# A two-layer recurrent loop on one core: constant waits that TensorE takes back, and the leaky sum as one scan of pairs

## What was changed

The waits of TensorE's loop compare with constants, and a matmul takes the count back (`then_inc(..., -2)`), so that no register is computed in the turn. Several waits (for the seeds, for the sigmoid and tanh that read a bank) are gone, as others imply them. The order of the products within a step is changed: the first half of the keep gate's products stands ahead of the second half of the reset gate's, and four matmuls of input products stand between the two halves of the candidate. In the second layer, `leak * h + gate * x` is one scan over 64 pairs on VectorE; GpSimd's product is gone, and the first layer's output waits for that scan.

```diff
@@ sizes and tiles
-        gx = sb("gx", [P, HALVES, B])
-        leaked = sb("leaked", [P, 2, HALVES, B])
-        pre1 = sb("pre1", [P, 2, HALVES, B])
-        h1_f = sb("h1_f", [P, 2, HALVES, B])
+        zero_leak = sb("zero_leak", [P, HALVES, B, 2])
+        h1_gx = sb("h1_gx", [P, 2, HALVES, B, 2])
+        h1_pre = sb("h1_pre", [P, 2, HALVES, B, 2])
@@ gpsimd
-            pool.wait_ge(leak_done, 1)
-            pool.wait_ge(first_in, 16 * len(FIRST_LOADS))
-            pool.tensor_tensor(leaked[:, 0], leak[:], cond_f[:], ALU.mult).then_inc(leaked_done, 1)
             def turn(n):
                 for u in range(BODY):
                     s = n * BODY + u
-                    pool.wait_ge(h1_done, 2 * (s + 2 + LAG))
-                    pool.tensor_tensor(leaked[:, (u + 1) % 2], leak[:], h1_f[:, u % 2],
-                                       ALU.mult).then_inc(leaked_done, 1)
-                    pool.tensor_tensor(x2[:, :, :, s], x1_f[:, u % LOOP], h1_f[:, u % 2],
+                    pool.wait_ge(gate_pre, s + LAG + 2)
+                    pool.tensor_tensor(x2[:, :, :, s], x1_f[:, u % LOOP], h1_gx[:, u % 2, :, :, 0],
                                        ALU.add).then_inc(x2_done, 1)
@@ scalar
                 for m in range(HALVES):
                     if cands is not None:
                         act.wait_ge(cand_done, cands + m)
-                    act.activation(flat(pre_rh[par][m]), flat(seed_rh[:, m]), ACT.Copy).then_inc(rh_seeded, STEPS)
+                    act.activation(flat(pre_rh[par][m]), flat(seed_rh[:, m]), ACT.Copy).then_inc(seeded, 1)
 
             def seed_keep(par):
-                act.activation(flat(pre_z[par]), flat(seed_z[:]), ACT.Copy).then_inc(z_seeded, 2 * STEPS)
+                act.activation(flat(pre_z[par]), flat(seed_z[:]), ACT.Copy).then_inc(seeded, 1)
 
             def seed_gate(par):
-                act.activation(flat(pre_g[par]), flat(seed_g[:]), ACT.Copy).then_inc(g_seeded, 2 * STEPS)
+                act.activation(flat(pre_g[par]), flat(seed_g[:]), ACT.Copy).then_inc(seeded, 1)
...
-                act.activation(h1_f[:, at], pre1[:, at], ACT.Tanh).then_inc(h1_done, 2)
+                act.activation(h1_gx[:, at, :, :, 0], h1_pre[:, at, :, :, 1], ACT.Tanh).then_inc(h1_done, 1)
@@ vector
-                dve.wait_ge(h_done, 2 * t + 4)
+                if not first or u >= LAG:
+                    dve.wait_ge(pre1_done, t - LAG + 1)
+                else:
+                    dve.memset(idle[:, LAG + u:LAG + u + 1], 0.0).then_inc(scanned, 1)
+                    dve.wait_ge(scanned, u + 1)
                 dve.tensor_tensor(x1_f[:, u % LOOP], x_in[:, slot, u % SLOT], none_h[:, nxt, :, :, 1],
-                                  ALU.add).then_inc(x1_done, 2)
+                                  ALU.add).then_inc(x1_done, 1)
 
             def second_gated(n, u):
                 s = n * BODY + u - LAG
                 dve.wait_ge(gate_done, s + 1)
-                dve.tensor_tensor(gx[:], gate_f[:], x1_f[:, (u - LAG) % LOOP], ALU.mult).then_inc(gx_done, 1)
+                dve.tensor_tensor(h1_gx[:, (u - LAG - 1) % 2, :, :, 1], gate_f[:], x1_f[:, (u - LAG) % LOOP], ALU.mult).then_inc(gx_done, 1)
 
             def second_sum(n, u):
                 s, at = n * BODY + u - LAG, (u - LAG) % 2
                 dve.wait_ge(gx_done, s + 1)
-                dve.wait_ge(leaked_done, s + 1)
-                dve.tensor_tensor(pre1[:, at], gx[:], leaked[:, at], ALU.add).then_inc(pre1_done, 1)
+                flat = lambda w: w.rearrange("p h b a -> p (h b a)")
+                dve.tensor_tensor_scan(flat(h1_pre[:, at]), flat(zero_leak[:]), flat(h1_gx[:, 1 - at]),
+                                       0.0, ALU.mult, ALU.add).then_inc(pre1_done, 1)
@@ tensor
-            def first_gates(u, count, count_next, between=None):
+            def quarter(out, weights, moving, k, m, taken=None):
+                for j in range(SLABS):
+                    mm = pe.matmul(out[32 * j:32 * j + 32], weights(k, j, m), moving(k), start=False, stop=k == 1,
+                                   tile_position=(0, 32 * j), skip_group_check=True)
+                    if taken and j == 1:
+                        mm.then_inc(taken, -2)
+                return mm
+
+            def first_gates(u, late_keep=None):
                 par, v, now = u // STEPS, u % STEPS, (u + 1) % 2
                 state = lambda k: none_h[:, now, k, :, 1]
-
-                def state_ready(k):
-                    pe.wait_ge(h_done, count_next if k else count)
-                    if k == 0:
-                        pe.wait_ge(cand_done, count)
-
-                recur(lambda m: pre_rh[par][m][:, 0, v, :], w_r, state, ready=state_ready, done=r_pre)
-                mm = recur(lambda m: pre_z[par][:, m, v, :], w_z, state)
-                if between:
-                    mm = between()
+                reset = lambda k, m, **kw: quarter(pre_rh[par][m][:, 0, v, :], w_r, state, k, m, **kw)
+                keep = lambda k, m: quarter(pre_z[par][:, m, v, :], w_z, state, k, m)
+                pe.wait_ge(h_done, 1)
+                reset(0, 0)
+                keep(0, 0)
+                keep(0, 1)
+                pe.wait_ge(h_done, 2)
+                reset(1, 0, taken=h_done).then_inc(r_pre, 1)
+                reset(0, 1)
+                reset(1, 1).then_inc(r_pre, 1)
+                keep(1, 0)
+                mm = keep(1, 1)
+                if late_keep:
+                    mm = late_keep()
                 mm.then_inc(z_pre, 1)
 
-            def first_cand(u, count, count_next):
+            def second_gate(u, sums=None):
+                s = u - LAG
+                gate = lambda k, m: quarter(pre_g[(s // STEPS) % 2][:, m, s % STEPS, :], col(wh1),
+                                            lambda k: h1_gx[:, (s - 1) % 2, k, :, 0], k, m)
+                pe.wait_ge(h1_done, 1)
+                if sums:
+                    pe.wait_ge(pre1_done, sums)
+                gate(0, 0).then_inc(h1_done, -1)
+                gate(0, 1)
+                gate(1, 0)
+                gate(1, 1).then_inc(gate_pre, 1)
+
+            def first_cand(u, hole):
                 par, v = u // STEPS, u % STEPS
-
-                def reset_ready(k):
-                    pe.wait_ge(rh_done, count_next if k else count)
-                    if k == 0:
-                        pe.wait_ge(r_done, count_next)
-
-                recur(lambda m: pre_rh[par][m][:, 1, v, :], col(uh), lambda k: rh_f[:, k],
-                      ready=reset_ready, done=cand_pre)
-
-            def second_ahead(u, state_count, seed_count):
-                pe.wait_ge(x1_done, state_count)
-                pe.wait_ge(g_seeded, seed_count)
-                ahead_second((u - STEPS) % LOOP, ((u - STEPS) // STEPS) % 2)
-
-            def second_gate(u, count):
-                s = u - LAG
-                pe.wait_ge(h1_done, count)
-                recur(lambda m: pre_g[(s // STEPS) % 2][:, m, s % STEPS, :], col(wh1),
-                      lambda k: h1_f[:, (s - 1) % 2, k]).then_inc(gate_pre, 1)
-
-            def turn(count):
-
-                after = [count] + [pe.compute_val(count + 1)]
-                first_gates(0, after[0], after[1], between=lambda: ahead_first(0, 1, 1, (1,)))
-                second_gate(0, after[1])
-                after += [pe.compute_val(count + c) for c in range(2, 8)]
-                ahead_b = pe.compute_val(2 * count + 14)
-                first_cand(0, after[0], after[1])
-                second_ahead(0, after[1], after[3])
-                pe.wait_ge(ahead_loaded[1], ahead_b)
-                pe.wait_ge(rh_seeded, after[5])
-                ahead_first(1, 0, 0)
-                pe.wait_ge(rh_seeded, after[7])
+                cand = lambda k, m: quarter(pre_rh[par][m][:, 1, v, :], col(uh), lambda k: rh_f[:, k], k, m)
+                pe.wait_ge(rh_done, 1)
+                cand(0, 0)
+                hole()
+                pe.wait_ge(rh_done, 2)
+                cand(1, 0).then_inc(cand_pre, 1)
+                cand(0, 1).then_inc(rh_done, -2)
+                cand(1, 1).then_inc(cand_pre, 1)
+
+            def loaded(par, gate, m, parts):
+                pe.wait_ge(ahead_loaded[par], 16)
+                ahead_first(par, gate, m, parts).then_inc(ahead_loaded[par], -16)
+
+            def turn():
+                first_gates(0, late_keep=lambda: ahead_first(0, 1, 1, (1,)))
+                second_gate(0)
+                first_cand(0, hole=lambda: loaded(1, 0, 0, (0,)))
+                ahead_second(LOOP - STEPS, 1)
+                ahead_first(1, 0, 0, (1,))
                 ahead_first(1, 0, 1)
 
-                first_gates(1, after[2], after[3])
+                first_gates(1)
                 ahead_first(1, 2, 0, (0,))
-                second_gate(1, after[3])
-                seeds_a = [pe.compute_val(count + c) for c in (9, 11)]
-                ahead_a = pe.compute_val(2 * count + 30)
```

(87 more changed lines are left out.)

## The computation

```python
def step(h, xs):                       # first layer
    xzt, xrt, xht = xs
    z = jax.nn.sigmoid(xzt + h @ U_z + vz)
    r = jax.nn.sigmoid(xrt + h @ U_r + vr)
    hh = jnp.tanh(xht + r * h @ U + vh)
    h_new = (1.0 - z) * h + z * hh
    return (h_new, h_new)
...
leak = 1.0 - alpha
def step(h, z_t):                      # second layer, z_t = x + first layer
    gate = jax.nn.sigmoid(h @ Wh.T + z_t @ Wz.T + b)
    h_new = jnp.tanh(h * leak + gate * z_t)
    return (h_new, h_new)
```

## Baseline

| what | before |
|---|---|
| median of 3 runs | 1039.88 us (1037.74 to 1040.82) |
| the profiled execution: its time, its span | 1039.51 us, 1037.7 us |
| PE, PEld busy | 970.0 us (93%), 807.0 us (78%) |
| DVE, ACT, POOL busy | 789.4 us (76%), 622.4 us (60%), 256.3 us (25%) |
| between 400 and 500 us: PE, DVE, ACT busy | 96.01, 70.28, 75.58 us |
| same stretch: granted clock | 1.00 |
| second layer's sum (L577), duration of one | 0.20 us |
| GpSimd's product (L269), mean of 256 | 321 ns |

### Profiler output for the unedited kernel

The page is one execution under the profiler, slowest core; times in us unless marked ns, Lnnn a source line. Parts: engine busy times, 40 slices in busy tenths (PEclk is TensorE's granted clock), DMA queues, the critical chain, the costliest instruction groups (busy, mean ns, idle before and its releaser), DMA issues.

```text
span 1037.7 us, 115126 instructions
## 1 busy us (share of the span) xinstructions
PE 970.0 (93%) x50964; PEld 807.0 (78%) x50964; DVE 789.4 (76%) x2496; ACT 622.4 (60%) x2795; POOL 256.3 (25%) x647
## 2 busy tenths in 40 slices
PE   5799999999999999999999998969999999999987
PEld 5699999999999999999999997436666655665655
DVE  2366767766667667766767675799999999999994
ACT  2577777777777777777777775324444444434440
POOL 0022222222222222222222222224223223222220
PEclk8899999999999999999999999979999999999999
DMA  5122321310100101101001001100001000001001
GB/s 208 51 82 68 104 81 57 108 32 25 33 23 25 33 25 27 31 23 35 23 25 33 25 23 32 26 1 24 23 23 45 23 23 23 23 23 41 27 23 41
DMA packets 38295, 42.02 MB, mean 40 GB/s; under 512 B 5120, under 2 KB 31232, under 8 KB 37120
## 3 DMA queue, kind: packets, MB, share of 16 engines
q1 hardware_dynamic: 36832, 40.55, 12.6%
q10 hardware_dynamic: 1440, 1.18, 0.4%
HBM read 32.80 MB, written 8.91 MB: 40 GB/s over the span
## 4 chain that ended last, share of the span: by engine, by line
PE 56%; DVE 31%; issue 8%; ACT 2%; DMA 1%; DVEq 1%; ACTq 0%; POOL 0%; POOLq 0%
PE bank L686 33%; PE bank L697 20%; DVE arena L613 10%; DVE wx L625 4%; DVE cx L629 4%; DVE cx L638 2%; DVE cx L642 2%; DVE none_h L555 2%; DVE wx L611 2%; DVE cx L634 2%; DVE y L653 2%; ACT cand_kept L373 1%; DMA bias<-in_bias 1%; PE bank L866 1%; PE bank L840 1%
## 5 line engine op out<-in xcount | busy, mean ns | idle before, releaser
L697 PE MATMUL bank<-x_ahead,wx 128*32 128x64 f32 x12376 | 291.1, 222 | 3.7 <-ACT bank L337 3.0
L686 PE MATMUL bank<-none_h,urz 128*32 128x32 f32 x16384 | 213.5, 200 | 21.3 <-DVE none_h L555 16.9
L697 PEld LDWEIGHTS bank<-x_ahead,wx 128*32 128x32 f32 x12376 | 220.5, 111 | 4.0 <-DMA x_ahead<-in_x 3.1
L686 PEld LDWEIGHTS bank<-none_h,urz 128*32 128x32 f32 x16384 | 191.7, 110 | 31.7 <-DVE none_h L555 25.2
L269 POOL TENSOR_TENSOR leaked<-leak,h_f 128x64 f32<-128x64 f32 x256 | 82.3, 321 | 487.0 <-ACT h_f L384 487.0
L543 DVE TENSOR_TENSOR rh_f<-r_f,none_h 128x32 f32<-128x32 f32 x512 | 112.9, 258 | 110.2 <-ACT r_f L364 110.2
L866 PE MATMUL bank<-x,wl 128*128 (+1 forms) x384 | 179.5, 607 | 0.9 <-DVE rank_rows L592 0.9
L424 ACT ACTIVATE arena<-bank,bl 128x512 f32<-128x512 f32 x96 | 66.0, 687 | 157.6 <-PE bank L866 157.6
L555 DVE TENSOR_TENSOR_SCAN none_h<-zero_z,cand_kept 128x64 f32<-128x64 f32 x512 | 121.4, 279 | 35.3 <-ACT cand_kept L373 17.6
L686 PE MATMUL bank<-rh_f,uh 128*32 128x32 f32 x8192 | 124.3, 199 | 11.2 <-DVE rh_f L543 3.5
L866 PEld LDWEIGHTS bank<-x,wl 128*128 128x128 f32 x384 | 71.5, 192 | 81.2 <-issue 79.7
(11 more groups left out here) (83 smaller groups left out, 1377.6 us busy)
## 6 DMA issues: line engine op xcount, KB each, us to landing
x_in<-in_x SPq DMA_DIRECT2D x34, 256.0 KB, 2.7
x_ahead<-in_x SPq DMA_DIRECT2D x130, 64.0 KB, 1.8
arena<-in_w SPq DMA_DIRECT2D x8, 1024.0 KB, 5.2
out<-y SPq DMA_DIRECT2D x32, 256.0 KB, 2.5
rank_rows<-in_bias_rows SPq DMA_DIRECT2D x1, 1024.0 KB, 4.9
arena<-scratch SPq DMA_DIRECT2D x64, 16.0 KB
cx<-in_cx SPq DMA_DIRECT2D x1, 768.0 KB, 4.4
wx<-in_wx SPq DMA_DIRECT2D x1, 768.0 KB, 7.3
```

Source lines behind the costliest of these rows:

```text
L686: mm = pe.matmul(out(m)[32 * j:32 * j + 32], weights(k, j, m), moving(k), start=False, stop=k == 1, tile_position=(0, 32 * j), skip_group_ ...
L697: mm = pe.matmul(out[32 * j:32 * j + 32], weights(k, j, m), moving(k), start=False, stop=False, tile_position=(0, 32 * j), skip_group_chec ...
```

## Timing with the edit

Change in run time: -2.6%.

The changed kernel takes 1011.76 us (median of 4 runs, 1009.7 to 1013.31), the kernel before, measured beside it, 1038.81 us (4 runs, 1035.76 to 1040.82): a ratio of 0.9741, 95% interval 0.9709 to 0.9773. That is 27 us, against 15 forecast. The profiled execution spans 1009.4 us with 112576 instructions, 2550 fewer; 257 of these are GpSimd's (390 for 647), and TensorE's matmuls and weight loads are as many as before (50964 each).

What follows compares the result with a forecast made beforehand. It took the recurrent loop as bound by a nearly full TensorE together with the state-to-state chain. Per turn 9.43 - 9.2 = 0.23 us, over 64 turns 15 us gained, giving 1025 us, between 1002 and 1044.

Steps and rivals of the forecast that it cites:

- The holes lie where registers are computed: TensorE's recurrent loop: some 0.7 us idle per four steps, including 0.40 at the turn's start and about 0.25 before the first step's candidate products.
- where 0.05 was allowed for: Loop's back edge: after the change it may keep 0.05 us per turn.
- A gain of 0.5 us a turn: TensorE's loop: removing register computations and most waits, and moving input products to where it would wait, counted as 0.5 us.
- The scan of 128 elements costs 0.37 us against 0.20: Second layer's sum on VectorE: scan 0.37 us against 0.20; sigmoid 0.1 us later, keep gate's products ahead cost another 0.08.
- The chain then takes 2.30 us a step: State-to-state chain: about 2.30 us per step against 2.22, 9.2 per turn against 9.43, gaining 15 us over 64 turns.
- GpSimd's product is off the path and brings nothing: Second layer: GpSimd's product, which the change removes, is off the path, so its removal gains nothing.
- The other side, 1048 us: Chain sets every step; scan adds its full 0.17 us: 2.39 a step, 9.56 a turn, 8 us more; slower given 0.15.

## Review

### Why the prediction was right in direction and range, and where it missed

The kernel got 2.6% faster (1038.81 to 1011.76 us). The main cause is the new waits of TensorE's loop, together with the counting that goes with them. With the new order, the scan and GpSimd's placement all kept, and only the waits and the counts put back to the old ones, the kernel took 1052.67 us; the new ones took 41 us off that. About half, 21.3 us, is the number of waits: with 18 implied waits a turn left out of that kernel and nothing else changed, it took 1031.39 us. The rest, 19.6 us, is a bundle: constants on TensorE in place of registers, and semaphores that go up by 1 instead of 2, which takes 12 instructions a turn off ScalarE and lets the second layer's tanh start 0.033 us after its input instead of 0.094. These two were not separated. Adding 18 always fulfilled constant waits a turn to the changed kernel gave 1027.3 us, 15.5 more. So fewer waits are worth 21.3 us with registers and 15.5 with constants, and constants with counts of 1 are worth 25.4 us with many waits (1052.67 to 1027.3) and 19.6 with few. The other parts by themselves are small or cost: VectorE's and GpSimd's side alone brought the kernel before to 1034.21 us (6 us off its 1040.55), and the new order on top of that brought it up to 1052.67 (18 more). The sum -6.3 + 18.5 - 21.3 - 19.6 is -29 us, against 27 measured; these kernels form a chain from the kernel before to the one after, so the 2 us are the difference between chips.

- *The holes lie where registers are computed, at the turn's start and ahead of the candidate's products of its first step.* Right as to the places. Measured as means over 200 to 300 us, the way from the state's first products to the candidate's products fell in the first step from 1.400 to 1.144 us and in the second, where a register was computed too, from 1.195 to 1.112; the way from the scan over the back edge to the next products fell from 0.560 to 0.467. The first step gave 0.252 of the 0.449 us that a turn lost. But registers are not all that makes the holes: leaving out waits, with all registers kept, took 0.150 us from the first step and 0.112 from the one that ends in the back edge. The idle time ahead of the candidate's products is 0.17 us in the trace of the kernel before, not 0.25, and 0.21 us of idle time is left at the back edge, with no register, where 0.05 was allowed for.
- *A gain of 0.5 us a turn from removed computations, waits and moved products.* Undersized for the waits, and wrong in sign for the moved products. Against the old waits and counts the new ones gave 0.66 us a turn (9.700 to 9.035 us), while the new order with its moved products, put alone into the kernel before, cost 0.22 (9.484 to 9.703; that kernel took 1052.0 us, 1.1% more than the kernel before). The 0.5 does not enter the forecast's sum, which goes by the chain.
- *The scan of 128 elements costs 0.37 us against 0.20, and the sigmoid comes 0.1 us later, with 0.08 from the new order at the same place.* The scan was right, 0.398 us on average. The two delays make 0.18 us, and with the old waits and counts they were there: the sigmoid came 0.16 to 0.19 us later in the second to fourth steps. In the changed kernel it came only 0.12 to 0.13 us later (about 0.65 us after the state's products instead of 0.52); the 0.06 us by which the tanh ahead of it starts sooner after its input would account for the rest. The prediction did not have this term. Put alone into the kernel before, the scan cost 8 us (1048.81).
- *The chain then takes 2.30 us a step, 9.2 a turn, so 15 us are gained.* This is the step that failed. The turn takes 9.04, from 9.48. The late sigmoid was charged in full to every step, but by the traces the candidate's products were not waiting for the reset gate alone: they stood behind TensorE's own products of the second layer's gate. With GpSimd moved away from r * h and nothing else changed, r * h took 191 ns for 259, and the candidate's products of the third and fourth step did not move (1.111 and 1.067 us after the state's, for 1.112 and 1.068). From the state's products to the candidate's tanh, the third and fourth step went from 1.624 and 1.619 us to 1.647 and 1.627, so the 0.13 us by which the sigmoid came later appears there as 0.02 and 0.01. The sum also leaves out the 0.05 us that it allows the back edge; with it, it would give 0.18 us a turn and 12 us. That the direction and the range held is in part luck: the moved products cost time where they were to save it, and the waits gave more than the 0.5 us counted for all three.
- *GpSimd's product is off the path and brings nothing.* Wrong in the changed kernel. Put back there with the old sum, it made the kernel 1.0% slower (1025.35 us, ratio 0.9841 for 0.9741): its 0.32 us fall on VectorE's keep product, which grows from 231 to 351 ns, and the next grows from 302 to 355, so that the scan of the state starts 0.36 us after the candidate's tanh instead of 0.24. It is still not what made the gain: with the old waits, moving GpSimd's work away from r * h (259 to 191 ns) was worth 4 us (1036.38), as it then fell on the two products that come next (229 and 224 to 331 ns each).
- *The other side, 1048 us, with the chain in every step bearing the scan in full.* It did not come about, as the candidate's products stood behind TensorE's own work. With the scan alone the kernel before did take 1048.81 us, but not by that way: its third step grew by 0.154 us, the others by -0.06 to +0.02, where 0.17 was to come in each.

The collision of the two engines agrees with the Trainium skill, SBUF — State Buffer, section Who interferes with whom: it says that an instruction of VectorE with two SBUF inputs contends with a GpSimd instruction that reads SBUF. All three products named here have two, and the profiles show 67 to 120 ns for it; the scan of the state has two as well, and took 348 ns beside GpSimd for 270 without. That more waits mean more instructions agrees with the Trainium skill, Perfetto Trace Analysis, section Identifying Dependency Chains, by which instructions with waits on several engines may have further ones inserted ahead of them; here 18 waits made 10 instructions a turn.

Three things stay open. The 21.3 us for fewer waits hold some that waited for more than was needed (both halves of the sigmoid ahead of the candidate's first products, both halves of the tanh ahead of the state's); the always fulfilled waits cost 15.5 us, in 10 instructions a turn for 12, so up to 6 us may be such real waiting, which was not separated. The 19.6 us hold, beside the computed registers, the comparison with a register, the loop over a counter that is used, the counts of 1 with ScalarE's 12 instructions a turn, and VectorE's first output waiting for another event; a kernel with the old counts of ScalarE and constants on TensorE, or the reverse, would tell, and was not run. Constant waits in the old order were not tried either. By the code, the new order is what makes the wait for the candidate's second half unneeded; no run shows this.

### What to carry to other kernels

Where an engine's queue is nearly full, count its instructions that do no work: waits that others imply, and registers computed for waits. Here the new waits and counts gave 41 us of 1053. Such instructions do not cost the same everywhere: ten that were spread over four steps cost 0.172 of their 0.218 us in the step behind the loop's back edge. Look at the other engines' side of a semaphore too: once ScalarE's counts went up by one, it lost 12 instructions a turn, and a tanh that the path goes by started 0.06 us sooner. Order the work so that one wait implies the others, and change the waits with it: the order under the old waits cost 1.1%. Before charging a delay to a chain, look at what else its next step was waiting for; and when an off-path engine's operation moves in time, look at which operations of its neighbour it now falls on.

### What the runs showed of the hardware

- TensorE's queue: 10 more instructions for fulfilled constant waits cost 0.218 us a turn (9.035 to 9.253), of which 0.172 us in the step behind the back edge. There the 64 weight loads take 0.92 us instead of 0.76.
- ScalarE: an operation that waits and adds 2 to a semaphore has a semaphore instruction ahead of it, and starts 0.094 us after its input is done; the same operation adding 1 has none and starts after 0.033 us.
- VectorE against GpSimd, whose operations take 0.32 to 0.35 us: a product of 32 columns takes 259 ns on average beside one instead of 192; one of 64 columns takes 302 to 355 instead of 224 to 231. A scan of the state takes 348 ns beside one for 270 without. In the kernels before and after none of these scans ran beside one, and they take 278 to 279 ns in both.
- A scan of 128 elements takes 398 ns on average. One of 64 takes 279 ns and one of 256 678 ns, so the time is nearly linear.
